# Row tiles with a ones block, the bonus added in PSUM by VectorE, and two feed-forward additions moved from GpSimd to VectorE

### What does this kernel compute?

```python
xa = ln(x);  sx = previous_token(xa) - xa
xxx = tanh((xa + sx * maa_x) @ maa_w1).reshape(b, l, 5, 32)
xxx = einsum('blfd,fde->blfe', xxx, maa_w2)
xk, xw, xv, xr, xg = xa + sx * (maa_stack + xxx)        # five mixes
w = exp(-exp(time_decay + tanh(xw @ td_w1) @ td_w2))
r, k, v, g = xr @ Wr.T, xk @ Wk.T, xv @ Wv.T, silu(xg @ Wg.T)
# per token and head:  a = k v^T;  out = r (u * a + s);  s = a + w * s
x1 = x + (groupnorm(out) * gn_w + gn_b) * g @ Wo.T
xc = ln(x1);  sx2 = previous_token(xc) - xc
xk2, xr2 = xc + sx2 * ffn_maa_k, xc + sx2 * ffn_maa_r
out = x1 + sigmoid(xr2 @ Wfr.T) * (square(relu(xk2 @ Wfk.T)) @ Wfv.T)
```

### What does the change do?

The low-rank tables are laid out anew. The five low-rank activations used to lie in one tile of three 32-row groups with a block of ones below, and each mix's second product was four matmuls over all 128 rows. Now each activation is written twice, to rows 0 to 31 and 64 to 95, with ones in rows 32 to 63 and 96 to 127, and each product is four matmuls over 64 rows, alternating between the upper and the lower half of the array. The tanh is ten activations instead of one. The second product of the decay is split in the same way, its input being made in both halves. The bonus is added to `ps_w` by VectorE after the sums, in place of the identity product on TensorE. The additions for the two feed-forward inputs go from GpSimd to VectorE. All five engines' lists are put in a new order. The low-rank table loaded for a layer shrinks from 4864 to 2688 columns.

```diff
-                for m in range(2):
+                for m, ranks in ((0, P), (1, DM)):
                     for c in range(CH):
-                        mm = nc.tensor.matmul(ps_m[0:ROWS, 0, m * N:(m + 1) * N], w1[:, c, m * ROWS:(m + 1) * ROWS], cols(xx, c),
+                        mm = nc.tensor.matmul(ps_m[0:ranks, 0, m * N:(m + 1) * N], w1[:, c, m * P:m * P + ranks], cols(xx, c),
                                               start=(c == 0), stop=(c == CH - 1))
...
-                for m in range(CH):
-                    mm = nc.tensor.matmul(chunk(ps_m, m), w2[:, j, m * P:(m + 1) * P],
-                                          lor[:, (j // 3) * N:(j // 3 + 1) * N], start=True, stop=True)
+                for m in range(2):
+                    for g in range(2):
+                        rows = slice(g * ROWT, (g + 1) * ROWT)
+                        mm = nc.tensor.matmul(chunk(ps_m, 2 * g + m), w2[rows, j, m * P:(m + 1) * P],
+                                              lor[rows, j * N:(j + 1) * N], start=True, stop=True)
                 mm.then_inc(mix_done, 1)
...
                 for h in range(2):
                     hold_x(h, exp_done, nth(2, s, h + 1))
-                    for m in range(2 * h, 2 * h + 2):
-                        mm = nc.tensor.matmul(chunk(ps_x, m), td2[0:DD, m * P:(m + 1) * P], tdt, start=True, stop=True)
-                    mm.then_inc(w_done, 1)
+                for m in range(2):
+                    for h in range(2):
+                        rows = slice(h * DD, (h + 1) * DD)
+                        mm = nc.tensor.matmul(chunk(ps_x, 2 * h + m), td2[rows, m * P:(m + 1) * P], tdt[rows, :], start=True, stop=True)
+                        if m:
+                            mm.then_inc(w_done, 1)
...
-            def bonus_mm(s):
-                pe.wait_ge(bonus_ready, nth(1, s, 1))
-                for b in range(2):
-                    mm = nc.tensor.matmul(ps_w[:, b, 0:2 * N], ident, bonus[:, b * HW:(b + 1) * HW],
-                                          start=False, stop=False, skip_group_check=True)
-                mm.then_inc(bonus_summed, 1)
...
+            def bonus_add(s):
+
+                dve.wait_ge(summed, nth(BATCHES, s, BATCHES))
+                dve.wait_ge(bonus_ready, nth(1, s, 1))
+                tt(halves(ps_w), halves(ps_w), pair(bonus), ALU.add).then_inc(bonus_summed, 1)
...
-            def c_key_in(s):
-
-                pool.wait_ge(xk_parts, nth(1, s, 1))
-                nc.gpsimd.tensor_tensor(xk[:, 0:W4], xk[:, 0:W4], o_ch[:, :], ALU.add).then_inc(xk_ready, 1)
...
+            def c_key_in(s):
+
+                dve.wait_ge(xk_parts, nth(1, s, 1))
+                tt(xk[:, 0:W4], xk[:, 0:W4], o_ch[:, :], ALU.add).then_inc(xk_ready, 1)
+
+            def c_receptance_in(s):
+                dve.wait_ge(xr_parts, nth(1, s, 1))
+                tt(xr[:, :], xr[:, :], xn_c[:, 0:W4], ALU.add).then_inc(xr_ready, 1)
...
-                act_on(lor[0:ROWS, :], ps_m[0:ROWS, 0, 0:2 * N], ACT.Tanh).then_inc(lora_act, 1)
+                for j in ORDER:
+                    row = j * DM % P
+                    for g in range(2):
+                        ins = act_on(lor[g * ROWT:g * ROWT + DM, j * N:(j + 1) * N],
+                                     ps_m[row:row + DM, 0, (j // 4) * N:(j // 4 + 1) * N], ACT.Tanh)
+                ins.then_inc(lora_act, 1)
```

More of the change, by code:

```diff
@@ L42 @@
 DM, DD, MIX = 32, 64, 5
-ROWS = 3 * DM
+ROWT = 2 * DM
 ORDER = (1, 0, 2, 3, 4)
@@ L131, in rwkv_kernel @@
         usel = u_flat[:, :].rearrange("p (q n m) -> p q n m", q=CH, n=BTH)
[L132 to L135, removed]
+        LW1, LW2 = 0, CH * MIX * DM
+        LTD1 = LW2 + MIX * E // 2
+        LTD2 = LTD1 + CH * P
+        lora = sb("lora", P, LTD2 + E // 2)
         w1 = lora[:, LW1:LW2].rearrange("p (c n) -> p c n", c=CH)
@@ L439, in opening @@
[L439 to L444, removed]
+                do(load_s0, 0)
+                do(load_pa, 0)
+                do(load_wa, 0, 2)
+                do(load_att, 0)
+                do(load_con, 0)
+                do(weights, 0, 5)
+                do(load_lora, 0)
+                do(load_wa, 0, 3)
+                do(load_wa, 0, 0)
@@ L445, in opening @@
+                do(load_x, 1)
+                do(load_wc, 0, 1)
+                do(load_att, 1)
+                do(load_wc, 0, 0)
+                do(load_wa, 0, 1)
+                do(load_v, 0, 0)
+                do(load_x, 2)
+                do(load_v, 0, 1)
+                do(load_v, 0, 2)
+                do(load_s0, 1)
+                do(load_pc, 0)
                 do(load_v, 0, 3)
+                do(load_att, 2)
                 do(load_v, 0, 4)
                 do(load_v, 0, 5)
-                do(load_wc, 0, 0)
+                do(weights, 0, 3)
@@ L449, in opening @@
+                do(load_v, 0, 6)
                 do(load_u, 0)
+                do(load_v, 0, 7)
+                do(load_v, 0, 8)
+                do(load_v, 0, 9)
+                do(load_v, 0, 10)
+                do(load_v, 0, 11)
+                do(load_v_bh, 0)
+                do(weights, 0, 6)
+                do(load_v, 0, 12)
+                do(load_wc, 0, 2)
+                do(load_v, 0, 13)
+                do(load_wc, 0, 3)
                 do(load_pg, 0)
             def slot(s):
-                do(weights, s - 2, 7)
@@ L469, in slot @@
[L469 to L474, removed]
+                do(weights, s - 1, 10)
                 do(load_v, s - 1, 14)
-                do(load_ffn, s - 2)
-                do(load_residual, s - 2)
+                do(load_x, s + 2)
+                do(weights, s - 1, 8)
                 do(load_v, s - 1, 15)
-                do(load_x, s + 2)
@@ L484, in slot @@
                 do(load_v, s, 2)
-                do(weights, s - 1, 8)
                 do(load_v, s, 3)
+                do(load_gate, s - 1)
                 do(load_v, s, 4)
+                do(weights, s - 1, 9)
+                do(load_ffn, s - 1)
+                do(weights, s - 1, 14)
                 do(load_v, s, 5)
-            def closing():
[L492 to L509, removed]
+                do(load_v_bh, s)
+                do(load_v, s, 6)
+                do(load_v, s, 7)
+                do(store_o, s - 1)
+                do(load_v, s, 8)
+                do(load_v, s, 9)
+                do(load_v, s, 10)
+                do(weights, s, 3)
+                do(load_o, s - 1)
+                do(weights, s, 5)
+                do(weights, s, 6)
+                do(load_v, s, 11)
+                do(load_v, s, 12)
+                do(load_s0, s + 1)
+                do(load_v, s, 13)
+                do(store_x, s - 2)
+                do(load_residual, s - 1)
+                do(weights, s, 7)
+            def closing():
                 do(load_v, 13, 14)
-                do(load_residual, 12)
+                do(weights, 13, 14)
+                do(weights, 13, 12)
                 do(load_v, 13, 15)
+                do(load_v_bh, 14)
                 do(load_v, 14, 0)
+                do(load_s0, 15)
                 do(load_v, 14, 1)
-                do(weights, 14, 7)
                 do(load_v, 14, 2)
-                do(weights, 13, 3)
                 do(load_v, 14, 3)
@@ L520, in closing @@
                 do(load_v, 14, 5)
+                do(weights, 14, 8)
                 do(load_v, 14, 6)
                 do(load_v, 14, 7)
-                do(weights, 14, 9)
                 do(load_v, 14, 8)
-                do(weights, 13, 5)
+                do(weights, 13, 10)
+                do(load_ffn, 13)
                 do(load_v, 14, 9)
-                do(load_v_bh, 14)
-                do(weights, 13, 14)
                 do(load_v, 14, 10)
                 do(load_v, 14, 11)
+                do(load_v, 14, 12)
+                do(weights, 14, 12)
+                do(weights, 13, 8)
                 do(store_o, 13)
[L532 to L535, removed]
+                do(weights, 14, 9)
+                do(load_v, 14, 13)
+                do(weights, 14, 10)
                 do(load_gate, 13)
-                do(weights, 13, 10)
                 do(load_o, 13)
+                do(load_v, 14, 14)
+                do(weights, 14, 5)
+                do(weights, 14, 6)
+                do(load_v, 14, 15)
+                do(weights, 14, 3)
                 do(store_x, 12)
-                do(weights, 14, 8)
-                do(load_ffn, 13)
                 do(load_residual, 13)
-                do(load_v, 14, 13)
-                do(load_v, 14, 14)
-                do(load_v, 14, 15)
                 do(load_v, 15, 0)
@@ L687, in slot @@
                 do(kv, s, 14)
-                do(kv, s, 15)
-                do(kv, s + 1, 0)
             def closing():
-                do(mix_add, 15, 0)
[L694 to L698, removed]
+                do(kv, 13, 15)
+                do(kv, 14, 0)
+                do(kv, 14, 1)
+                do(kv, 14, 2)
```

(217 more changed lines are left out.)

217 lines of the change are left out of this document (78 added, 139 removed).

### What did one profiled run look like?

One profiled execution on the slowest core, in us unless ns is written; L12 is line 12 of the kernel. 1 busy time (PEld: TensorE's weight loads), 2 busy tenths in 40 slices (PEclk: granted clock), 3 DMA queues, 4 the chain that ended last, 5 costly groups with the idle time before them and its releaser, 6 DMA issues.

```text
span 1356.2 us, 20444 instructions
## 1 busy us (share of the span) xinstructions
PE 1251.4 (92%) x7360; PEld 921.9 (68%) x7360; DVE 1150.5 (85%) x1187; ACT 674.4 (50%) x1362; POOL 847.9 (63%) x644
## 2 busy tenths in 40 slices
PE   4999899999999999999999999999999999987766
PEld 3887677686767678676776867677686766764424
DVE  2499998998989899998989989898998999999710
ACT  3434354644555464455546446554644646453543
POOL 1488587585848757684874858487485847666401
PEclk9999999999999999999999999999999999998888
DMA  7475655555646555874656647455654636656210
GB/s 281 135 219 159 175 158 158 163 155 136 177 122 161 154 163 164 248 228 137 170 152 191 190 127 231 140 161 155 161 155 126 175 106 167 178 140 174 82 54 14
DMA packets 256660, 215.06 MB, mean 159 GB/s; under 512 B 107184, under 2 KB 240432, under 8 KB 254256
## 3 DMA queue, kind: packets, MB, share of 16 engines
q1 hardware_dynamic: 204336, 191.75, 49.6%
q10 hardware_dynamic: 52224, 22.02, 5.9%
HBM read 176.99 MB, written 36.70 MB: 158 GB/s over the span
## 4 chain that ended last, share of the span: by engine, by line
PE 51%; DVE 30%; ACT 9%; issue 6%; DMA 2%; POOL 1%; SPq 1%; ACTq 0%; DVEq 0%
PE ps_x L760 18%; PE ps_x L769 16%; DVE ring L1088 14%; PE ps_m L809 7%; DVE ring L1097 6%; PE ps_w L857 3%; ACT xn_c L1394 2%; DVE x L1150 2%; ACT L1394 2%; PE ps_x L823 2%; PE ps_x L818 2%; DVE xm L1079 2%; PE ps_w L877 1%; DVE ovar L1130 1%; DVE sx L1064 1%
## 5 line engine op out<-in xcount | busy, mean ns | idle before, releaser
L608 POOL TENSOR_TENSOR ring<-key,v_rep 128x888 f32<-128x888 f32 x256 | 533.3, 2083 | 72.5 <-DMA v_rep<-v_chan 72.0
L1088 DVE TENSOR_TENSOR_SCAN ring<-ps_d,ring 128x448 f32<-128x448 f32 x512 | 527.4, 1070 | 0.0
L1097 DVE TENSOR_TENSOR ring<-ring,ps_r 128x896 f32<-128x896 f32 x256 | 275.3, 1075 | 34.0 <-ACT ps_r L1394 31.6
L615 POOL TENSOR_TENSOR xm<-xm,xa 128x896 f32<-128x896 f32 x80 | 164.3, 2054 | 128.4 <-DVE xm L1079 128.4
L809 PE MATMUL ps_m<-lor,lora 128*128 128x224 f32 x640 | 142.1, 365 | 27.5 <-ACT lor L1394 21.5
L809 PEld LDWEIGHTS ps_m<-lor,lora 128*128 128x128 f32 x640 | 114.9, 189 | 57.4 <-ACT lor L1394 28.2
L629 POOL TENSOR_TENSOR xm<-xm,xa 128x896 f32<-128x896 f32 x16 | 30.8, 1927 | 196.4 <-ACT xm L1394 196.4
L857 PE MATMUL ps_w<-ring,con 128*32 128x224 f32 x2048 | 123.3, 361 | 3.3 <-DVE o_bh L1123 2.0
L1394 ACT ACT_TABLE_LOAD x80 | 102.6, 1283 | 40.1 <-PE ps_x L769 24.5
L769 PE MATMUL ps_x<-w_o,o_ch 128*112 128x512 f32 x256 | 115.7, 605 | 7.2 <-DVE o_ch L1145 7.2
L760 PE MATMUL ps_x<-xk,w_fk 128*128 128x224 f32 x512 | 105.6, 367 | 9.5 <-POOL xk L620 9.5
(11 more groups left out here) (81 smaller groups left out, 1701.0 us busy)
## 6 DMA issues: line engine op xcount, KB each, us to landing
v_rep<-v_chan SPq DMA_DIRECT2D x1024, 112.0 KB, 2.7
v_chan<-v_x ACTq DMA_DIRECT2D x16, 448.0 KB, 3.2
v_head<-v_x ACTq DMA_DIRECT2D x32, 224.0 KB, 5.0
g_mid<-gate ACTq DMA_DIRECT2D x16, 448.0 KB, 3.3
v_bh<-v_head SPq DMA_DIRECT2D x16, 448.0 KB, 4.8
gate<-g_mid SPq DMA_DIRECT2D x16, 448.0 KB, 3.9
o_head<-o_bh SPq DMA_DIRECT2D x16, 448.0 KB, 2.7
o_ch<-o_head SPq DMA_DIRECT2D x16, 448.0 KB, 4.0
```

The source lines that it names most:

```text
L608: nc.gpsimd.tensor_tensor(tile_of(i)[:, :, :, 1:T], key_b, v_rep[:, n % VRING].rearrange("p q (j t) -> p j q t", t=T)[:, :, :, 0:T - 1], A ...
L615: nc.gpsimd.tensor_tensor(by_seq(xm[n % 2][:, :]), by_seq(xm[n % 2][:, :]), now(xa), ALU.add).then_inc(xm_ready, 1)
L1088: ins = nc.vector.tensor_tensor_scan(state, decay, state, 0.0, ALU.mult, ALU.add)
L1097: tt(tile, tile, rec_b.unsqueeze(1).broadcast_to([P, PAIR, CH * T]), ALU.mult).then_inc(read_done, 1)
```

### How long did it take before?

| | us |
|---|---|
| time, median of three runs | 1354.4 |
| the profiled execution's own time | 1358.01 |
| its span in the trace | 1356.2 |
| TensorE matmul busy, 7360 instructions | 1251.4 (92%) |
| VectorE busy | 1150.5 (85%) |
| ScalarE busy | 674.4 (50%) |
| GpSimd busy | 847.9 (63%) |
| second decay product (L823), TensorE, 128 instructions | 28.4 |
| key addition and receptance addition (L620, L624), GpSimd, 16 each | 33.3 and 33.4 |
| residual addition (L1150), VectorE, 16 | 42.5, mean 2655 ns |

### What was expected?

TensorE was taken as the wall at about 79.3 us a step, then VectorE at 77.3, 2.0 less, or 28 us over 14 steps; 1354.4 - 28 + 3 (opening) - 1 (tail) = 1328 us, 8 in 10 within 1304 to 1350.

### Did it help?

Change in run time: +0.24%.

The kernel after takes 1359.79 us (median of nine, 1357.74 to 1362.54), the kernel before in the same comparison 1355.6 us: a ratio of 1.0024, 95% interval 1.0016 to 1.0033. The change is slower by a quarter of a per cent. The profiled execution of after took 1358.14 us.

A forecast was written before the change was run, and what follows sets the result against it.

The forecast's parts named there:

- The tail: End of the kernel: gains about 1 us from a faster key addition.
- the ten activations: Tanh on ScalarE as ten short activations at 351 ns each: about 3.0 us more, on the path in the opening.
- the half that was forecast: Mixing products on TensorE as pairs on separate 64-row halves: 8.9 us a step halved, giving 4.4.
- The decay product: Second decay product on TensorE, 28.4 us in the table: the same halving gives 0.9 us a step.
- the identity product: Product on TensorE that added the bonus, 28.6 us: it goes, giving 1.8 us a step.
- The sum of 7.1 us a step: TensorE's relief from mixing, decay and identity products together, bringing TensorE to about 70 us a step.
- The three terms: TensorE savings a step: mixing products 4.4 us, second decay product 0.9, identity product 1.8.
- VectorE becomes the wall: VectorE rises from 71.9 to about 76.0 us a step; with some 1.3 of waits a step takes 77.3.
- the bonus addition: New work on VectorE, reading PSUM like the 1058 ns row: 1.1 us.
- the key addition: One of two input additions on VectorE, reading SBUF twice: about 1.5 us.
- the receptance addition: The other input addition on VectorE, reading SBUF twice: about 1.5 us.
- The other side: GpSimd's traffic holds up VectorE's additions and old waits partly stay: 81.8 us a step, kernel 1389 us; slower: 0.10.

### Why was the prediction wrong?

**What happened.** The kernel was forecast at 1328 us and took 1359.79, against 1355.6 before. The main cause is the low-rank tanh. The change writes it as ten short activations instead of one, and TensorE, which needs all of them before the next mixing product, stands still meanwhile: 3.73 us a step instead of 1.59. With two activations in place of the ten (the other eight left out), and all else of the change kept, the kernel took 1320.18 us; with ten activations put into the kernel before, and nothing else changed, it took 1432.03. Beside both the kernel before took 1357.18. What was left of the gain, 0.4 us a step in the middle (79.2 to 78.8), made up for the 7.4 us that the opening lost in the profiled executions, and not for more. The tail, forecast to gain 1 us, gained 0.3.

**The step that failed.** The prediction said that the ten activations take about 3.0 us more "on an engine half idle, but on the path in the opening". The size was right: 3.58 us against 0.54. The place was wrong. The cost was charged once, 3 us in the opening, and at nothing in the other steps. But the ten are on TensorE's path in every step, because its list has only two short ring sums (1.84 us; one of 0.96 in the old list) to do between the product that feeds the tanh and the product that reads it. The trace of before said so already: TensorE stood idle 21.5 us ahead of the mixing products for the tanh's result, 1.59 us in a step of the middle, and whatever the tanh grows by is added to that. It grew by 3.04 us, the second ring sum covers 0.9 of them, and the stop grew by the 2.14 that are left. So TensorE's list with its longer stop, and not VectorE as forecast, sets the step of the finished kernel. The share of an engine's busy time (50%) says nothing about the one operation that another engine waits for.

**The term that was missing.** The longer stop also costs the clock. Before, a stop of 1.59 us left the granted clock at 1.00. After the stop of 3.73 us the next mixing group took 1.86 us instead of 1.03 and the ring sums 1.66 instead of 0.96, 1.5 us more. The steps differ (in one of ten in the middle none was slow), but over the whole kernel the mixing groups, the ring sums and the turn products behind this stop cost 20.5 us more than with two activations, which is again 1.5 us a step over 14 steps. The trace of before had such a case, in its closing:

```profile
1220.72 9.23 PE L760 MATMUL ps_x<-xk,w_fk 128*128 128x224 f32 x32 [3.01 <-POOL xk L620]
```

Behind that stop of 3.01 us a product took 9.23 us that takes 6.22 elsewhere, so a price for a longer stop could have been read there. The granted clock of the 4.8 us behind that stop is 0.65, between the two levels of 1.2 and 2.4 GHz, as part of them ran at the lower one; over the middle 480 us it is 0.98 instead of 1.00. The Trainium skill, "TensorE: Matmul & The Clock Gate", section "What's actually happening", says that an idle array falls to 1.2 GHz and comes back to 2.4 once it is kept busy; by that, the trace agrees, as the next mixing group is at 1.03 us again. With two activations the stop was 1.08 us and nothing behind it was slow. No run has the longer stop without the slow matmuls, so their shares in the loss are known from these rows only.

**TensorE's relief.** The row pairs do overlap. A mixing group takes 1.03 us instead of 1.78, so 58% and not the half that was forecast, and with two activations the five cost 82.5 us in all against 142.1 before: 3.7 us a step saved for 4.4 predicted. The decay product gave 0.7 us a step (28.4 to 16.6 over 16) for 0.9, the identity product the 1.8 forecast. In the finished kernel the mixing products show 93.1 us, since one group in five runs at the lower clock. The sum of 7.1 us a step was too high; by the windows, TensorE's work in a step is 76.9 us before (466.25/480 of 79.2) and 72.4 with two activations (456.82/480 of 76.1), 4.5 less. The three terms come to 6.2, and 1.7 were taken back. Rows of the kernel before and of the one with two activations show 1.3 of them, 21.2 us over 16 steps: the first decay product, now twice as wide, rose from 27.6 to 31.2 us, the low-rank product from 53.3 to 56.1, the ring sums from 123.3 to 128.5, and the eight weight products by 9.6 together. Why the last two rose was not isolated.

**VectorE.** The forecast that VectorE becomes the wall, at 76.0 us of work a step and 77.3 us in all, fits only the kernel with two activations: there it is busy 98.7% (473.79 of 480 us), 75.1 us of a step of 76.1. That the step would get shorter still with less work on VectorE was read from this share alone and not tried. In the kernel after it is busy 95.0% (455.92 of 480), and its main wait is for what TensorE delivers late:

```profile
DVE xm L1046 <- PE ps_m L783: 64.9, 35, 14.6
...
PE ps_m L783 <- ACT lor L1390: 54.9, 15, 4.9
```

before, VectorE waited 30.3 us for the mixing products. Of its new work, the bonus addition took 1.09 us (1.1 predicted), the key addition 1.86 and the receptance addition 1.18 (1.5 each predicted, 3.04 together). These are the 4.1 us a step that were forecast, but VectorE's work rose by only 2.7 (43.3 us over 16), to 74.6 and not 76.0, because other operations got shorter in the new lists: the product of key and receptance for the bonus alone fell from 29.5 to 17.1 us. That was not foreseen. The key addition is the longer of the two as it meets GpSimd. One of them on VectorE, and the GpSimd operation beside it:

```profile
763.56 2.36 DVE L1127 TENSOR_TENSOR xk<-xk,o_ch 128x896 f32<-128x896 f32 x1
```

```profile
762.87 2.09 POOL L599 TENSOR_TENSOR ring<-key,v_rep 128x888 f32<-128x888 f32 x1
```

It begins at 763.56 and ends 0.96 us after GpSimd's operation has ended at 764.96, where the shortest of the sixteen key additions takes 1.07. The Trainium skill, "SBUF — State Buffer", section "Who interferes with whom", says that a VectorE operation with two inputs in SBUF and a GpSimd operation that reads SBUF take turns and the later waits for the whole of the earlier; by that rule the wait lasts till 764.96 and the addition then runs at its own length, and the trace agrees (0.96 us for 1.07).

**Two rivals.** The new order of the lists also brings 26 more table loads on ScalarE (106 for 80, 136.0 us for 102.6) and moved nearly every operation. Both were kept in the kernel that took 1320.18 us, so neither explains the loss. With the whole change in the lists of the kernel before, and its three additions fitted in there, the kernel took 1502.48 us. With the two input additions back on GpSimd it took 1423.89 us, as they made another stop there.

**The other side.** The way to a slower kernel that was named, GpSimd's traffic holding up VectorE's additions, is not what happened: the two input additions cost 3.04 us a step, where that way needed 5.3. The real way, the ten activations on the path, was priced once, for the opening. Even there they cost 6.5 us where 3 were forecast, and they cost more in each step behind it.

### What carries over to other kernels?

When a change cuts one operation into many on an engine that is half idle, look for who waits for the last of them. If the waiting engine is the one that sets the step and has nothing else to do in its list at that point, every microsecond counts once a step, and on TensorE it can be paid again in slow matmuls, as here behind stops of 3.0 to 4.5 us: 2.9 us more of stop and 2.4 us of slow matmuls made a step of the kernel before 5.0 us longer. Price a saving on the busiest engine only after the waits inside its own list have been carried over from the old trace and stretched by what the change does to them.

### What did the runs show of the hardware that was not expected?

- An activation of 32 rows by 224 columns lasts 347 ns, one of 32 by 448 about 530 (1.06 us for two) and one of 96 by 448 lasts 540. So rows cost next to nothing, and each further piece costs its whole length: ten pieces took 3.58 us for what one did in 0.54. The pieces do not overlap, while the gate's two activations ahead of them, 541 ns each, take 0.98 us together.
- Matmuls behind a stop of TensorE: after stops of 1.08 and 1.59 us none was slow. After 3.00 us a product took 9.38 us instead of 6.32 (7.8 at the least in twelve steps), after 4.52 us a group took 3.35 instead of 1.78. After 3.73 us in one trace the first group was slow throughout (1.86 us instead of 1.03); after 3.72 us in another the first took only 1.12 us and the slow ones came behind it; after 3.74 us in a further step of the first trace none of the next four groups was slow. So the length of a stop alone does not say where, or whether, slow matmuls follow.
- Two matmuls on the upper and the lower 64 rows overlap in float32, but a group of eight instructions takes 1.03 us instead of 1.78, 58% and not 50%.
